# A gated-delta-rule stage whose instruction order comes from tables: new tables, and two 64-row products of the block inverse alternated

## What was changed

Three things change. In `pe_inverse` the second lower 64-row product (P64b) and the first upper one (U64a) become one piece, PU64, whose matmuls alternate. The lower ones contract partitions 0 to 63 into partitions 64 to 127, the upper ones the other way round. `in_order` no longer asserts that a stream's times rise: a key that lies behind is raised to the one before it. And all four tables have new numbers, many of them far behind, so that such a piece follows directly the one before it in its stream.

```diff
         if at is not None:
-            assert start + at >= piece[0], (n, at, piece)
-            due.append((start + at, n, start, stream))
+            due.append((max(start + at, piece[0]), n, start, stream))
 ...
-TURN = 70.0
-FSTEP = 6.53
+TURN = 69.87
+FSTEP = 6.96
 ...
 AT = {
 ...
-    "pk0": -9.2, ... "k0": -7.64, "k1": 2.86, "k2": 9.34, "k3": 10.86, "ks": 12.58, "kT0": 12.18, ...
-    "pq0": 11.91, ... "pv0": 24.24, "pv1": 24.42, "pv2": 24.54, "pv3": 26.83,
-    "v0": 30.77, "v1": 34.38, "v2": 39.76, "v3": 40.45, "vs": 40.39, "pw0": 41.25, ...
-    "w0": 42.36, "w1": 43.1, "w2": 43.37, "w3": 46.16, ...
-    "sub0": 34.42, "sub1": 34.75, "sub2": 35.36, "sub3": 35.9, ... "U0": 49.51, "P16": 47.59, "P16c": 49.68, "TU16": 50.56,
-    "P32": 56.72, ... "TU32": 62.3, ... "P64a": 69.33, "P64b": 70.78, ... "U64a": 77.29, "U64b": 79.61, ...
-    "KS": -0.29, "R": 1.98, "QS": 1.66, "TR": 2.59, "V": 3.16, "AV": 5.9, "S": 5.81, ... "RECUR": 92.72, "STEP": 8.49, "OUT": 16.99,
+    "pk0": -1.38, ... "k0": 2.48, "k1": 13.34, "k2": -105.17, "k3": -143.44, "ks": 11, "kT0": 14.07, ...
+    "pq0": 13.39, ... "pv0": 24.17, "pv1": -276.1, "pv2": 30.11, "pv3": -174.72,
+    "v0": 29.66, "v1": 36.68, "v2": -76.18, "v3": -122.09, "vs": 35.49, "pw0": 36.74, ...
+    "w0": -63.88, "w1": 43.77, "w2": 50.78, "w3": 51.85, ...
+    "sub0": 39.17, "sub1": -210.61, "sub2": -49.27, "sub3": 20.19, ... "U0": 57.24, "P16": 52.63, "P16c": 47.76, "TU16": 53.69,
+    "P32": 55.2, ... "TU32": 67.43, ... "P64a": 70.1, "PU64": 75.32, ... "U64b": 79.31, ...
+    "KS": -3.8, "R": -264.07, "QS": 2.59, "TR": 3.1, "V": 2.97, "AV": 6.58, "S": 11.19, ... "RECUR": 93.04, "STEP": 8.73, "OUT": 22.27,
 }
 FIRST = {
 ...
-    "pv0": 24.61, ... "v1": 42.23, "v2": 42.57, "v3": 44.8, ... "pw0": 44.69, ... "sub0": 34.49, ... "U0": 48.07, "P16": 47.8,
+    "pv0": 37.79, ... "v1": 45.93, "v2": 6.04, "v3": -349.46, ... "pw0": -48.2, ... "sub0": 41.7, ... "U0": 60.53, "P16": 52.13,
 }
 FINAL = {
 ...
-    "v0": 28.62, "v1": 37.79, "v2": 39.05, "v3": 40.35, ... "pw0": 41.68, ... "sub0": 33.81, ... "P16": 48.22, ... "OUT": 17.24,
+    "v0": 26.59, "v1": 45.56, "v2": 37.97, "v3": -226.97, ... "pw0": 48.62, ... "sub0": 36.33, ... "P16": 48.75, ... "OUT": 20.51,
 }
 START = {
-    "x": -100.78, ... "g_d": 4.4, "qin": -95.55, "qin2": -93.21, ...
+    "x": -300.15, ... "g_d": 29.96, "qin": -311.95, "qin2": -97.16, ...
 }
 ...
-        for r, out in enumerate((b3, b2)):
-            yield at(k)["P64a" if r == 0 else "P64b"]
-            pe.wait_ge(*s["T32"](0, k))
-            pe.wait_ge(*s["Tf"](0, k))
-            if r:
-                pe.wait_ge(*s["U32"](0, k))
-            for j in range(8):
-                ins = pe.matmul(out[halves[1], j * 2 * C:(j + 1) * 2 * C], CMf[halves[0], 8 * r + j, halves[1]], Tf[halves[0], 8 * r + j, :], start=True, stop=True)
-            ins.then_inc(s["P64p"].sem, 1)
-        for r, out in enumerate((b3, b2)):
-            yield at(k)["U64a" if r == 0 else "U64b"]
-            pe.wait_ge(*s["P64"](r, k))
-            pe.wait_ge(*s["U32"](0, k))
-            pe.wait_ge(*s["UBd"](0, k))
-            for j in range(8):
-                ins = pe.matmul(out[halves[0], j * 2 * C:(j + 1) * 2 * C], P4[halves[1], 8 * r + j, :], UB[k % 2][halves[1], 8 * r + j, halves[1]], start=True, stop=True)
-            ins.then_inc(s["U64p"].sem, 1)
+        def lower(r, out, j):
+            return pe.matmul(out[halves[1], j * 2 * C:(j + 1) * 2 * C], CMf[halves[0], 8 * r + j, halves[1]], Tf[halves[0], 8 * r + j, :], start=True, stop=True)
+
+        def upper(r, out, j):
+            return pe.matmul(out[halves[0], j * 2 * C:(j + 1) * 2 * C], P4[halves[1], 8 * r + j, :], UB[k % 2][halves[1], 8 * r + j, halves[1]], start=True, stop=True)
+
+        yield at(k)["P64a"]
+        pe.wait_ge(*s["T32"](0, k))
+        pe.wait_ge(*s["Tf"](0, k))
+        for j in range(8):
+            ins = lower(0, b3, j)
+        ins.then_inc(s["P64p"].sem, 1)
+        yield at(k)["PU64"]
+        pe.wait_ge(*s["U32"](0, k))
+        pe.wait_ge(*s["P64"](0, k))
+        pe.wait_ge(*s["UBd"](0, k))
+        for j in range(8):
+            low, up = lower(1, b2, j), upper(0, b3, j)
+        low.then_inc(s["P64p"].sem, 1)
+        up.then_inc(s["U64p"].sem, 1)
+        yield at(k)["U64b"]
+        pe.wait_ge(*s["P64"](1, k))
+        for j in range(8):
+            ins = upper(1, b2, j)
+        ins.then_inc(s["U64p"].sem, 1)
```

More of the change, by code:

```diff
@@ L338 @@
 AT = {
[9 rows of a table removed]
-    "osz": 7.49, "ssq": 0.18, "red": 2.0, "rn": 4.18, "ogn": 4.94, "oTp": 6.9, "oT": 8.1, "wout0": 9.67, "wout1": 9.9, "y": 11.34, "RECUR": 92.72, "STEP": 8.49, "OUT": 16.99,
[10 rows of a table added]
+    "wout1": -4.41, "y": 12.07, "RECUR": 93.04, "STEP": 8.73, "OUT": 22.27,
 }
 FIRST = {
[9 rows of a table removed]
-    "ssq": 0.71, "red": 2.0, "rn": 3.42, "ogn": 6.18, "oTp": 7.11, "oT": 8.25, "wout0": 9.14, "wout1": 9.16, "y": 12.39, "RECUR": 92.72, "STEP": 8.47, "OUT": 16.51,
[11 rows of a table added]
 }
 FINAL = {
[9 rows of a table removed]
-    "Sd": 0.43, "osz": 8.28, "ssq": 0.98, "red": 2.0, "rn": 2.56, "ogn": 6.21, "oTp": 5.83, "oT": 9.53, "wout0": 9.74, "wout1": 9.76, "y": 16.57, "RECUR": 92.72, "STEP": 8.48, "OUT": 17.24,
[10 rows of a table added]
+    "wout1": -157.95, "y": 13.14, "RECUR": 92.63, "STEP": 8.9, "OUT": 20.51,
 }
 START = {
[4 rows of a table removed]
[4 rows of a table added]
+    "fill1": 71.63, "cwp": -151.33, "cwe": -72.97,
 }
@@ L1686 @@
 ATTN = {
-    "slot": -2.29, "split": 4.0, "T1": 2.39, "T1c": 2.97, "max": 6.0, "N": 17.56, "T2": 19.95, "T2c": 20.77, "exp": 21.92, "expc": 22.61, "pv": 25.2, "oTc": 34.48, "oTt": 34.75, "on": 35.53,
+    "slot": -2.29, "split": 4, "T1": 2.39, "T1c": 2.97, "max": 6, "N": 17.56, "T2": 19.95, "T2c": 20.77, "exp": 21.92, "expc": 22.61, "pv": 25.2, "oTc": 34.48, "oTt": 34.75, "on": 35.53,
 }
```

## What the kernel has to compute

```python
def _chunk_gated_delta_rule(q, k, v, g, beta, chunk=CHUNK):
    q = _l2norm(q) * Dk ** (-0.5)
    k = _l2norm(k)
    ...
    M = jnp.where(tri_s, jnp.einsum('bhnci,bhndi->bhncd', k_b, k) * decay, 0.0)
    Tinv = jax.scipy.linalg.solve_triangular(eye + M, jnp.broadcast_to(eye, M.shape), lower=True)
    u = Tinv @ v_b
    w = Tinv @ (k_b * jnp.exp(g)[..., None])
    attn_loc = jnp.where(tri, jnp.einsum('bhnci,bhndi->bhncd', q, k) * decay, 0.0)
    ...
    def step(S, inp):
        v_new = u_i - w_i @ S
        o_i = qg_i @ S + a_i @ v_new
        S = S * jnp.exp(gl_i)[..., None, None] + jnp.einsum('bhck,bhcv->bhkv', kd_i, v_new)
        return (S, o_i)

# _L0_attn: qkvz = x @ W_qkvz ; conv of 4 taps, silu ; the rule above ;
#           og = o * silu(z), RMS norm ; y = og @ W_out
# then: ternary feed-forward, attention, mixture of experts, feed-forward
```

## Baseline

| what | value |
|---|---|
| time, median of 3 runs (lowest, highest) | 1722.78 us (1720.83, 1734.18) |
| profiled execution, its own time | 1731.8 us |
| its span | 1729.5 us |
| granted TensorE clock, mean | 0.937 |
| PE busy | 1500.0 us (87%) |
| DVE busy | 1053.2 us (61%) |
| ACT busy | 856.0 us (49%) |
| POOL busy | 524.4 us (30%) |

### Profiler output for the unedited kernel

The page is one execution under the profiler, slowest core; times in us unless marked ns, Lnnn a source line. Parts: engine busy times, 40 slices in busy tenths (PEclk is TensorE's granted clock), DMA queues, the critical chain, the costliest instruction groups (busy, mean ns, idle before and its releaser), DMA issues. The chain is left out here.

```text
span 1729.5 us, 35705 instructions
## 1 busy us (share of the span) xinstructions
PE 1500.0 (87%) x13996; PEld 1070.0 (62%) x13996; DVE 1053.2 (61%) x2150; ACT 856.0 (49%) x1726; POOL 524.4 (30%) x558
## 2 busy tenths in 40 slices
PE   4558989898998979999898988989699977888998
PEld 3335757575776757666576766767466664454855
DVE  6887575756767565675757667575634435564344
ACT  4345555555565555656556565655344306566310
POOL 3832223232323323222332323232224316531100
PEclk9768999999999989999999999999899989899899
DMA  4112111210111111011112101110310030000200
GB/s 143 41 44 45 28 22 31 43 27 10 29 33 22 39 35 26 11 29 33 22 35 39 28 9 32 30 23 14 95 50 13 13 93 13 1 1 2 74 0 25
DMA packets 142485, 56.39 MB, mean 33 GB/s; under 512 B 109776, under 2 KB 134992, under 8 KB 142064
## 3 DMA queue, kind: packets, MB, share of 16 engines
q1 hardware_dynamic: 133424, 48.20, 12.1%
q10 hardware_dynamic: 8896, 5.91, 1.1%
HBM read 37.11 MB, written 16.97 MB: 31 GB/s over the span
## 5 line engine op out<-in xcount | busy, mean ns | idle before, releaser
L1126 POOL TENSOR_TENSOR og<-og,sz 128x256 f32<-128x256 f32 x128 | 92.9, 726 | 615.0 <-DVE og L1069 408.4
L527 PE MATMUL banks<-wv,xT 128*128 128x512 f32 x256 | 137.6, 678 | 61.6 <-DVE Yv L916 56.2
L916 DVE SCALAR_TENSOR_TENSOR Yv<-banks,cwall,Yv 128x511 f32<-128x511 f32 (+2 forms) x192 | 133.0, 742 | 52.4 <-ACT Yv L756 52.3
L903 ACT ACTIVATE junk<-og 128x512 f32<-128x512 f32 x64 | 40.3, 630 | 185.9 <-POOL og L1126 185.5
L734 PE MATMUL banks<-wo,oT 128*128 128x256 f32 x512 | 129.4, 397 | 0.0
L527 PEld LDWEIGHTS banks<-wv,xT 128*128 128x128 f32 x256 | 52.0, 217 | 121.0 <-issue 119.8
L527 PE MATMUL banks<-wqk,xT 128*128 128x512 f32 x256 | 125.7, 618 | 1.1 <-ACT vn L820 1.1
L663 PE MATMUL banks<-wz,xT 128*128 128x256 f32 x512 | 125.6, 389 | 0.0
L734 PEld LDWEIGHTS banks<-wo,oT 128*128 128x128 f32 x512 | 96.0, 197 | 21.2 <-ACT oT L908 8.6
L1055 DVE TENSOR_TENSOR St<-Sd,banks 128x256 f32<-128x256 f32 x64 | 26.8, 419 | 134.5 <-PE banks L712 130.7
L1133 POOL TENSOR_TENSOR rn<-ss,c_half 128x4 f32<-128x4 f32 x64 | 64.5, 1007 | 145.0 <-DVE ss L1083 144.9
(11 more groups left out here) (364 smaller groups left out, 3672.7 us busy)
## 6 DMA issues: line engine op xcount, KB each, us to landing
cm_d<-CM SPq DMA_DIRECT2D x32, 256.0 KB, 4.2
wqk<-in_L_attn_W_qkvz SPq DMA_DIRECT2D x8, 512.0 KB, 4.7
wv<-in_L_attn_W_qkvz SPq DMA_DIRECT2D x8, 512.0 KB, 3.8
wz<-in_L_attn_W_qkvz SPq DMA_DIRECT2D x16, 256.0 KB, 2.9
wo<-in_L_attn_W_out SPq DMA_DIRECT2D x16, 256.0 KB, 3.1
blk<-cm_d SPq DMA_DIRECT2D x128, 16.0 KB, 1.8
t_d<-tb SPq DMA_DIRECT2D x16, 128.0 KB, 1.7
Td<-t_d SPq DMA_DIRECT2D x128, 16.0 KB, 1.9
```

The lines of the kernel that those rows point to most:

```text
L527: ins = pe.matmul(bank[b][:, :], xT[:, d, b * S + of_batch, :], w[:, d, :], start=(d == 0), stop=(d == KD - 1))
L916: v.scalar_tensor_tensor(y, bank[b][:, 0:T - j], conv_w(k, t)[:, 3 - j:4 - j], y, ALU.mult, ALU.add).then_inc(s["tap"].sem, 1)
L1126: pool.tensor_tensor(og[:, n, :, :], og[:, n, :, :], sz[q % 2][:, b, :].rearrange("p (h d) -> p h d", h=VR), ALU.mult).then_inc(s["osz"].s ...
```

## A guess before measuring

TensorE was taken as the fullest engine in the first stage's steady part. 1722.8 - 23 (taps) - 10 (alternation) = 1690, with a little for other idle time 1686 us; 1648 to 1726 in 8 of 10 cases.

## Timing with the edit

New time over old: 0.9381, so faster.

The changed kernel takes 1620.14 us (median of four runs, 1616.43 to 1621.71) against 1725.28 us for the kernel before in the same runs: 0.9381 of it, 95% interval 0.9338 to 0.9425. That is 105 us less, where 37 us less were forecast. The profiled execution took 1618.92 us, its span is 1617.1 us.

A forecast was written before the change was run, and what follows sets the result against it.

The forecast's parts named there:

- PE's largest wait: Second value projection waiting for VectorE's taps of the first part: 34.5 us in 12 heads, 2.9 us each.
- the move of the taps: All three taps keyed ahead of sub in the 14 middle heads: 41 us at most, about 23 us stay.
- a little: Other idle time closed by the full re-ordering, taking the sum from 1690 to 1686 us.
- strongest rival: VectorE chains keep their length, later pieces add 1.5 us a head: near 1740 us; slower by over 1% 0.14.
- The alternation: Merged 64-row pair in the time of one group: 14 us less PE work, some 10 reach the end.
- The ends: Head and tail keep sub ahead of their taps, gain nothing; opening's cost and gain may cancel: zero.

## Review

### Why the prediction was wrong

**The main cause.** The kernel became 105 us faster (1620 against 1725 us) through the new order of all engines, not through the alternated products: with those alone the kernel before took 0.9936 of its time, and without them the changed kernel took 0.9424 of it instead of 0.9381, still about 90 us less at the least. In the middle heads lie 73.5 of the 112 us between the traces, 28.9 of them idle time of PE and 44.5 its busy time, of which up to 20.6 are clock. There the order works at a 7 us chain of small VectorE steps, the sub chain. All else that VectorE does in that part of a head stands behind it in its queue: the taps, the state, the outputs of the recurrence and their residuals. In the new order PE and ScalarE have enough before them that does not need these. In one head PE has the second value projection and an output product, 7.1 us with some slow clock in it, from 504.93 on, while sub runs from 505.26 to 512.29. In a head at full clock the two take 5.4 us, products of the recurrence fill the rest, and PE stands 1.05 us at the end of the chain. With one of these orders put back into the changed kernel, everything is lost or most of it: sub ahead of the last two taps, ratio 1.0107 to the kernel before; ScalarE's silu behind its square of the gated output, 0.9757; the projection behind the recurrence's next products, 0.9747. PE's idle time in 13 periods of the middle heads rises by these from 56.5 us to 149.1, 88.1 and 95.9. That these orders are needed is shown so; that they are the whole cause is not, since the same stretch rebuilt in the old order gained only 23 us.

**The wait was named rightly, its worth was not read rightly.** The prediction took PE's largest wait, 34.5 us for the taps in 12 heads, found its cause in VectorE's order (sub between the first tap and the other two), and gave 23 us for the move of the taps. After the change that wait is gone. But with the taps moved alone in the kernel before, the time was 1.0043 of it: the wait of 34.5 us vanished and PE waited 49.2 us for ScalarE's copy of V, where it had waited 12.7. With the silu moved as well it was 1.0045, with the projection too 0.9989. Only with the filling work moved too (the output product behind the projection, transposes and 16-row products behind the next pair) did it gain, 0.9851. So the step that failed is the reading of a named wait as its own price. What PE waited for was mostly one and the same block, VectorE in the sub chain, and the row named only the first who asked. The same step failed a second time, and this one made the forecast too small: "a little", 4 us, for all other idle time that the full re-ordering closes, without a row behind it. With the 23 us that makes 27 us for the new tables, and they brought some 90 or more. The prediction's own strongest rival, that the wait changes its name, is what happens to the single move; it is not what happens to the whole re-ordering. ScalarE's silu, scaling and copy of V stood behind a square that waited 5.77 us, with none of them waiting for it. By the Trainium skill, "TensorE: Matmul & The Clock Gate", section "Architectural detail: the array is 16× 32×32, not 1× 128×128", ScalarE and VectorE take their queues strictly in order; the trace agrees with the 5.77 us.

**The alternation was about right.** About 10 us were given to it. The merged piece takes 1.15 us where one group took 1.14. The alternation alone, with the lower product moved to the place of the upper one, brought 11 us in the old order. In the new order it brought some 7 us (intervals that overlap), as part of the work saved would have fallen into waits. This is as the Trainium skill has it in the same page's Part 3, "The mechanism", where matmuls on different tiles of the array overlap.

**The clock was left out of the sum.** No term stood for it, and it is worth up to 20.6 us in the 13 periods of the middle heads, by the sum of (1 - granted clock) x length. The clock records of the two traces have 16 stretches at 1.2 GHz (0.50) there before and 8 after. Eight of the 16 begin within 0.8 us of PE's start on the second value projection, behind its wait for the taps (3.1 to 3.5 us). So the wait that the prediction named also cost clock. One such head before (timeline of PE, then a window of 4 us: length, busy us and instructions of PE, PEld, DVE, ACT and POOL, granted clock, DMA share, GB/s); the same 8 records take 3.60 us in a head where the clock stayed up, with the taps moved alone:

```profile
1006.17 5.37 PE L527 MATMUL banks<-wv,xT 128*128 128x512 f32 x8 [3.45 <-DVE Yv L916]
```

```profile
1006.40:1010.40 4.00, 4.00 (x6) 1.57 (x6) 1.67 (x6) 2.77 (x6) 2.26 (x3) 0.57 0.32 32
```

In most of the other heads the clock fell behind the decay products. In the head below PE had stood 1.16 us for the query's silu, then 0.18 and 0.53 us, before it fell:

```profile
468.40:472.40 4.00, 3.01 (x19) 2.15 (x19) 2.89 (x12) 3.01 (x7) 0.00 (x0) 0.79 0.13 12
472.40:476.40 4.00, 4.00 (x13) 2.52 (x13) 3.76 (x8) 0.60 (x1) 0.00 (x0) 0.50 0.00 0
476.40:480.40 4.00, 2.56 (x9) 1.84 (x9) 3.93 (x8) 1.48 (x2) 0.73 (x1) 0.85 0.14 37
```

and in the changed kernel:

```profile
504.20:508.20 4.00, 4.00 (x12) 1.80 (x10) 3.59 (x15) 3.74 (x7) 0.00 (x0) 0.60 0.00 0
508.20:512.20 4.00, 4.00 (x16) 2.59 (x15) 3.83 (x6) 2.51 (x5) 0.00 (x0) 0.97 0.00 0
```

Here PE stood only 0.55 us around the decays, and the fall costs about 1.7 us instead of 3.4. To take the wait for the taps away is not enough to keep the clock up: with the taps moved alone the bound of its cost rose from 36 to 55 us, as the clock was then low for longer behind the decays and behind the wait for V. How far the shorter idle time is the reason, and how far the dense projection behind the decays, was not separated: the kernel before with the projection moved there still lost up to 44 us to the clock.

**The ends were given nothing.** The prediction let the opening, the first and the last head stand at zero, since sub stays ahead of the taps in the keys of both heads. Counted from where each head's first product with its decay mask starts, it took 15.2 us less from the first head to the second, 10.7 less from head 14 to head 15, 9.3 less from there to the end of the first layer's forward products and 7.7 less behind them; the opening took 4.1 us more. That is 39 us of the 112. Part of it belongs to the middle heads' keys: with only their sub chain, silu or projection put back, the first of these stretches went from 66.2 us up to 71.9, 72.4 and 71.8, the second from 66.2 to 78.0, 70.9 and 72.3. No run took the other tables alone, so which of their keys did the rest stays open.

**What stays open in the middle.** The stretch around sub, rebuilt in the old order (taps ahead of sub, silu ahead of the square, projection and output product behind the decays), brought 17.2 of the 73.5 us. It closed 20.1 of the 28.9 us of PE's idle time that the changed kernel closes. What is left to the changed kernel is 56.3 us, and of these 8.8 are idle time and 47.5 busy time. The clock accounts for at most 33 of the 47.5 (48 against 15 us), and the alternation for 6.5, by its reversal in the changed kernel. The rest, some 8 us, is not explained. Nor were the orders isolated that bring the clock and the idle time down, such as that of the query's silu, still waited for 14.0 us where the changed kernel waits 0.5.

### What to carry to other kernels

With engines that take their queues in order, a wait in the rows names the first one who asks for what a blocked engine holds back, so before a price is put on its removal, follow the blocked engine's queue: all that stands behind the same chain will be the next name. Look instead for how much work the fullest engine has that needs nothing from the blocked one, and compare it with the length of the chain (7 us here). Count PE's busy time and its clock with the waits: with the taps and the silu moved in the old order PE stood idle 5.9 us less and was busy 14.4 us longer for the same work. And an order undone in a good kernel tells what it is worth there (63 to 125 us), while the same order put into the old kernel tells another thing (nothing), so test both ways before calling a cause small.

### What the runs showed of the hardware

Three single orders put back cost 63, 65 and 125 us, and their sum is more than twice the whole gain of 105 us: costs of orders do not add.

In the changed kernel PE stood still inside groups of 32-row products, with no wait shown (issue), here between 520.93 and 522.65 us, 23.2 us in 13 periods against 8.6 before (timeline of PE):

```profile
519.86 1.07 PE L585 MATMUL banks<-Td,CM 32*32 32x32 f32 x103
522.65 0.40 PE L585 MATMUL banks<-Td,CM 32*32 32x32 f32 x25 [1.72 <-issue]
```

The products within such a group start some 9 ns apart (128 records in 1.29 us). What the gap is was not tried. It is not tied to the new order: from 240 to 1140 us it took 6.5 us before, 20.7 with the alternation alone in the old order, 21.6 in the changed kernel and 17.5 there with the alternation undone. In the changed kernel it is PE's largest idle item.
